# State space step: where the low part of the output weights is made, and where the transposes stand among TensorE's matmuls

## The chip, the core and the metric

The kernel runs on one core of a Trainium2 chip. The metric is the device time of one execution in microseconds (us).

## What is computed

A decoder of two layers over x of 8 sequences x 128 tokens x 512: attention, cross attention over a context, a linear layer with LoRA, then a Mamba2-like state space mixer, a second cross attention and a routed linear layer; a residual sum and a layer norm stand after each. The change touches the mixer alone, whose reference is, cut to what matters:

```python
proj = hidden_states @ in_proj_w.T
gate, xBC, dt = jnp.split(proj, [INTER, INTER + CONV_DIM], axis=-1)      # INTER = 128 heads * 64
conv = depthwise causal convolution of xBC, 4 taps, + conv_b
x, Bm, Cm = jnp.split(silu(conv), [INTER, INTER + NG * SS], axis=-1)     # NG = 8 groups, SS = 128
dA = clip(softplus(dt + dt_bias)) * A;  cs = cumsum(dA)
Lmat = where(tri, exp(cs[l] - cs[s]), 0)
Y = (einsum(Cm, Bm) * Lmat) @ (x * dt) + x * D
yg = Y * silu(gate)
rstd = rsqrt(mean(square(yg of a group)) + EPS)
out = (yg * rstd * norm_w) @ out_proj_w.T
```

## The kernel before

Products in float32 are made of three fp32r matmuls: each operand is split into a high part (a copy rounded to fp32r, made on ScalarE by `high`) and a low part (the operand less its high part). `split_products` (L214, its matmuls at L222) issues high*high, high*low and low*high for each block of 128 of the contraction.

The mixer is `state_space` (L907). The 8192 inner columns are 64 chunks of 128 (two heads), eight to a group. A function `run` (L1013) gives every engine the same order: for each group, eight steps (one chunk n each, in pairs i = 0, 1 of a loop), then a tail; the last group stands in code of its own. The order within a step is written out by hand for each engine, and semaphores tie the engines together. In step n, all 1024 tokens in two halves of 512:

- **TensorE** (L1527): `differences` of the cumulated decays (L1541) of half 0; `turn_x(0)`, four transposes of the activated x of half 0 into a bank of ring_y (L1533); then, for the next chunk n + 1, the x projection of half 0 (12 matmuls, tile m_x, after a wait for wi_lo); turn_x(1), differences(1), the x projection of half 1 and the gate projection of both halves (24 matmuls, tile m_g); at last the 32 small products decay * xdt into m_y (L1566). turn_x(half) waits for the activated x (xs_ready) and for the ring_y bank, which VectorE frees when it has made m_yg of that half of the step before.
- **ScalarE** (L1232): for each half Exp of the decays (L1235), and `tap` (L1170), the first tap of the next chunk's convolution out of the projected bank; then the high part m_woh of the chunk's 128 rows of the output weights, scaled by the norm weights (L1241, `high` at L1163), the high part m_wih of the input weights of chunk n + 2 (L1244), the Silus of xs for the next chunk (L1176) and of its gate (L1251).
- **VectorE** (L1371): for each half `hold` (L1390, the differences out of their bank), m_xdt (L1375), the mask of the decays (L1381), and the other three taps (`convolve`, L1295); then the low part m_wol of the output weights (L1399, raw_out * norm weight - m_woh in one scalar_tensor_tensor), then m_yg of both halves (L1405), which frees the banks of y.
- **GpSimd** (L1134): the low part m_wil of the input weights of chunk n + 2 (L1137, `low` at L1121), which counts wi_lo; then for each half m_yg * gate (L1143), its square (L1146) and the running sum m_squares (L1149).
- **SP** (L1094): the loads of the decays, of the input weights of chunk n + 4 (after wi_lo) and of the output weights of chunk n + 2 (after wo_lo).

The tail of a group projects the next group's B and C, adds up the squares for rstd, splits yg into high and low parts and multiplies it with the group's m_woh and m_wol. It takes m_wol only then.

Of the kernel before, what the change touches and what calls it, by code (L numbers as in the profile page):

```python
# [13 lines left out]
P = 128  # L14
# [58 lines left out]
def at(i, n=1):  # L73

    return slice(i, i + n) if isinstance(i, int) else bass.ds(i, n)


def carry(eng):

    eng.nop(nofuse=True)  # L80
# [133 lines left out]
def split_products(nc, out, left, right, first=True, last=True):  # L214

    n = len(left)
    for k in range(n):
        (lh, ll), (rh, rl) = left[k], right[k]  # L220
        for m, (a, b) in enumerate(((lh, rh), (lh, rl), (ll, rh))):
            ins = nc.tensor.matmul(out, a, b, start=first and k == 0 and m == 0,  # L222
                                   stop=last and k == n - 1 and m == 2)
    return ins
# [682 lines left out]
def state_space(nc, c, t, res, norm, parts, w_dt, dt_bias, w_chunks, w_out, w_bc, chunk_params, bc_params):  # L907
# [11 lines left out]
    with ExitStack() as s:  # L919
# [3 lines left out]
        def sem(name):  # L923
            return c.enter_context(nc.semaphore("m_" + name))
# [56 lines left out]
        raw_out_sem = [sem("raw_out0"), sem("raw_out1")]  # L981
        raw_bc_sem, bc_hi, bc_lo, bc_ready = (sem(n) for n in ("raw_bc", "bc_hi", "bc_lo", "bc_ready"))
        wi_hi, wi_lo, wo_hi, wo_lo = (sem(n) for n in ("wi_hi", "wi_lo", "wo_hi", "wo_lo"))
        tapped, conv_link, xs_ready = (sem(n) for n in ("tapped", "conv_link", "xs_ready"))
        decayed, masked = sem("decayed"), sem("masked")
        gated, squared, summed = (sem(n) for n in ("gated", "squared", "summed"))
# [45 lines left out]
        def left(n, ahead):  # L1032

            return not isinstance(n, int) or n + ahead < CHUNKS

        def col(n, k):
            return par[:, bass.ds(n * C_N + k, 1)] if not isinstance(n, int) else par[:, n * C_N + k:n * C_N + k + 1]
# [5 lines left out]
        with nc.Block() as block:  # L1043
# [61 lines left out]
            @block.gpsimd  # L1105
            def _(pool):
                nc.gpsimd.iota(rate_i, pattern=[[-1, NH]], base=-1, channel_multiplier=0).then_inc(rate_made, 1)
                nc.gpsimd.memset(diff_s[:, :], 1.0).then_inc(diff_made, 1)
                nc.gpsimd.memset(diff_l[:, :, :], 0.0).then_inc(diff_made, 1)
                nc.gpsimd.memset(squares[:, :], 0.0).then_inc(diff_made, 1)  # L1110
                for i in range(2 * PARTS):
                    pool.wait_ge(diff_made, 3 + i)

                    nc.gpsimd.affine_select(out=diff_l[:, :, :], in_=diff_l[:, :, :], compare_op=ALU.not_equal,
                                            fill=-1.0, base=-(B * (i // 2) + STRIP * (i % 2)),
                                            pattern=[[-1, B], [0, P]], channel_multiplier=1).then_inc(diff_made, 1)
                pool.wait_ge(diff_made, 3 + 2 * PARTS)
                pool.sem_inc(summed, 2)

                def low(dst, src, high_part, done):  # L1120
                    nc.gpsimd.tensor_tensor(dst, src, high_part.bitcast(F32), ALU.subtract).then_inc(done, 1)  # L1121

                def split_bc(turn):
                    for m in range(2):
                        pool.wait_ge(bc_hi, nth(turn, 2, m))
                        carry(pool)
                        low(ygl[m][:, :, :], raw_bc[:, :, m * P:(m + 1) * P], ygh[m][:, :, :], bc_lo)

                split_bc(0)
                for n in range(2):  # L1130
                    pool.wait_ge(wi_hi, n + 1)
                    low(wil[n][:, :, :], raw_in[n][:, :, :], wih[n][:, :, :], wi_lo)

                def step(g, k, ch, n, i):  # L1134
                    if left(n, 2):
                        pool.wait_ge(wi_hi, n + 3)
                        low(wil[i][:, :, :], raw_in[i][:, :, :], wih[i][:, :, :], wi_lo)  # L1137
                    for half in range(2):
                        y = yg[:, at(ch), half * H:(half + 1) * H].rearrange("p a n -> p (a n)")
                        ring_y.wait_taken(pool, y_use(g, ch, 2 + half))  # L1140
                        ring_g.wait_taken(pool, gate_use(g, ch - 1, half))
                        carry(pool)
                        nc.gpsimd.tensor_tensor(y, y, gate[:, i, half], ALU.mult).then_inc(gated, 1)  # L1143
                        pool.wait_ge(gated, n * 2 + half + 1)
                        carry(pool)
                        nc.gpsimd.tensor_tensor(gate[:, i, half], y, y, ALU.mult).then_inc(squared, 1)  # L1146
                        pool.wait_ge(squared, n * 2 + half + 1)
                        sums = squares[:, half * H:(half + 1) * H]
                        nc.gpsimd.tensor_tensor(sums, sums, gate[:, i, half], ALU.add).then_inc(summed, 1)  # L1149

                def tail(g, more):
                    if more:
                        ring_y.to_read(pool, y_use(g, 0, STATS + 1))
                        carry(pool)
                        nc.gpsimd.memset(squares[:, :], 0.0).then_inc(diff_made, 1)
                        pool.wait_ge(diff_made, g + 4 + 2 * PARTS)

                run(pool, step, tail, lambda g: split_bc(g + 1))

            @block.scalar  # L1160
            def _(act):
                def high(dst, src, done, scale=1.0):
                    nc.scalar.activation(dst, src, ACT.Copy, scale=scale).then_inc(done, 1)  # L1163
# [68 lines left out]
                def step(g, k, ch, n, i):  # L1232
                    for half in range(2):
                        ring_d.wait_taken(act, n * 2 + half)
                        nc.scalar.activation(decay[:, half], decay[:, half], ACT.Exp).then_inc(decayed, 1)  # L1235
                        if left(n, 1):
                            act.wait_ge(xs_ready, n * 2 + half + 1)
                            tap(x_place(g, ch, half), half, col(n + 1, C_TAP + 3), col(n + 1, C_BIAS))
                    act.wait_ge(raw_out_sem[i], (g * 4 + k) * 16 + 16)
                    carry(act)  # L1240
                    high(woh[:, at(ch), :].rearrange("p a n -> p (a n)"), raw_out[i][:, :], wo_hi, col(n, C_NORM))  # L1241
                    if left(n, 2):
                        act.wait_ge(raw_in_sem[i], (g * 4 + k) * 16 + 32)
                        high(wih[i][:, :, :], raw_in[i][:, :, :], wi_hi)  # L1244
                    if left(n, 1):
                        for half in range(2):
                            silu(x_place(g, ch, half), xs[:, 1 - i, half], half, xs_ready)
                        for half in range(2):
                            bank = ring_g.to_read(act, gate_use(g, ch, half), half)
                            act.wait_ge(summed, n * 2 + half + 1)  # L1250
                            nc.scalar.activation(gate[:, 1 - i, half], bank[:, :], ACT.Silu).then_inc(ring_g.freed, 1)  # L1251
# [35 lines left out]
            def _(dve):  # L1287
# [83 lines left out]
                def step(g, k, ch, n, i):  # L1371
# [21 lines left out]
                    for half in range(2):  # L1393
                        hold(half)
                        weights(half)
                        if left(n, 1):
                            convolve(x_place(g, ch, half), half, lambda k: col(n + 1, k))
                    dve.wait_ge(wo_hi, n + 1)
                    nc.vector.scalar_tensor_tensor(  # L1399
                        out=wol[:, at(ch), :].rearrange("p a n -> p (a n)"), in0=raw_out[i][:, :], scalar=col(n, C_NORM),  # L1400
                        in1=woh[:, at(ch), :].rearrange("p a n -> p (a n)").bitcast(F32),
                        op0=ALU.mult, op1=ALU.subtract).then_inc(wo_lo, 1)
                    for half in range(2):
                        bank = ring_y.to_read(dve, y_use(g, ch, 2 + half), half)
                        nc.vector.scalar_tensor_tensor(  # L1405
# [51 lines left out]

            @block.tensor
            def _(pe):
                def project(ring, use, half, high, low):  # L1460

                    bank = ring.to_fill(pe, use, half)
                    toks = slice(half * H, (half + 1) * H)
                    split_products(nc, bank[:, :], [(high[:, k], low[:, k]) for k in range(KT)],
                                   [(xh[:, k, toks], xl[:, k, toks]) for k in range(KT)]).then_inc(ring.filled, 1)

                def project_gate(use, half, i):

                    project(ring_g, use, half, wih[i][:, :, 0:P], wil[i][:, :, 0:P])

                def project_x(use, half, i):
                    project(ring_x, use, half, wih[i][:, :, P:], wil[i][:, :, P:])

                def project_bc(place, u):
                    project(place[0], place[1], u % 2, ygh[u // 2], ygl[u // 2])
# [51 lines left out]
                def step(g, k, ch, n, i):  # L1527
# [18 lines left out]

                    pe.wait_ge(diff_in, n * 64 + 64)
                    differences(0)
                    turn_x(0)
                    if left(n, 1):  # L1550
                        pe.wait_ge(wi_lo, n + 2)
                        project_x(x_place(g, ch, 0)[1], 0, 1 - i)
                    turn_x(1)
                    differences(1)
                    if left(n, 1):
# [723 lines left out]
```

## Time and profile before

| what | value |
|---|---|
| median of 3 runs (lowest, highest) | 2384.12 us (2384.04, 2386.61) |
| the profiled execution: its own time | 2386.77 us |
| its span, first to last instruction | 2385.0 us |
| TensorE matmul busy in the span | 93% |
| VectorE, ScalarE, GpSimd busy | 69%, 48%, 32% |
| mean granted TensorE clock, share of full | 0.972 |

The profile is one execution. Durations are taken from it; the time of the kernel is the median of the runs. A busy matmul row of TensorE does not mean that it is at its peak, since matmuls are pipelined and overlap. A wait is put down to the engine and line whose event came last.

### The profile page before, as it was taken

What the parts mean: (1) busy time and instruction counts of PE and PEld (TensorE: products, weight loads), DVE (VectorE), ACT (ScalarE), POOL (GpSimd) and SP (SyncE); (2) the same over time, 40 slices, a digit from 0 to 9 for tenths busy, and PEclk for the clock granted to TensorE, in tenths of its full rate; (3) what the DMA queues carried; (4) which work ended last, traced back from release to release, by engine and by line L of the source; (5) the groups of instructions that cost most, each with busy time, mean ns of one, the idle gap of its engine ahead of it and who ended that gap; (6) DMA issues with size and microseconds to landing.
All of it is one profiled execution on the core that took longest, in us unless ns stands there. A gap on an engine that the chain in (4) does not pass through costs nothing. (4 is left out here: it accounts for less than half of the span.)

```text
span 2385.0 us, 39975 instructions
## 1 busy us (share of the span) xinstructions
PE 2219.1 (93%) x12992; PEld 1786.6 (75%) x12992; DVE 1642.6 (69%) x2422; ACT 1139.7 (48%) x1639; POOL 751.4 (32%) x519
## 2 busy tenths in 40 slices
PE   7999887899999999999999999999997799999987
PEld 6777665678777777777777777777876688777766
DVE  5445667886786686687687687587596565656567
ACT  4444423564464464464464465465363155445441
POOL 0000022463373363364364275265164100000001
PEclk9999888999999999999999999999997899999988
DMA  3000102111011011011011011011010200010000
GB/s 124 9 18 0 37 22 67 47 54 36 28 54 36 27 54 36 27 54 36 27 46 44 15 54 49 14 54 40 14 46 6 92 1 10 0 40 0 1 1 36
DMA packets 39421, 80.96 MB, mean 34 GB/s; under 512 B 8712, under 2 KB 10376, under 8 KB 39368
## 3 DMA queue, kind: packets, MB, share of 16 engines
q1 hardware_dynamic: 39288, 80.01, 10.0%
q8 instruction: 31, 0.51, 0.1%
q0 software_dynamic: 80, 0.26, 0.0%
q14 instruction: 22, 0.18, 0.0%
HBM read 77.37 MB, written 2.88 MB: 34 GB/s over the span
## 5 line engine op out<-in xcount | busy, mean ns | idle before, releaser
L1295 DVE SCALAR_TENSOR_TENSOR m_conv<-m_x,m_par,m_conv 128x508 f32<-128x508 f32 (+2 forms) x384 | 284.8, 742 | 55.1 <-ACT m_conv L1170 32.8
L1235 ACT ACTIVATE m_decay<-m_decay 128x1024 f32<-128x1024 f32 x128 | 135.8, 1061 | 305.6 <-DVE m_decay L1390 305.5
L1121 POOL TENSOR_TENSOR m_wil<-m_raw_in,m_wih 128x1024 fp32r<-128x1024 f32 x64 | 152.4, 2383 | 274.4 <-ACT m_wih L1163 274.4
L1149 POOL TENSOR_TENSOR m_squares<-m_squares,m_gate 128x512 f32<-128x512 f32 x128 | 217.5, 1699 | 10.0
L222 PE MATMUL m_x<-m_x_high,m_wih 128*128 128x512 f32 x512 | 214.7, 419 | 4.4 <-DVE m_conv L1295 4.4
L1414 DVE TENSOR_TENSOR m_ygl<-m_yg,m_ygh 128x512 fp32r<-128x512 f32 x128 | 88.9, 694 | 181.6 <-ACT m_ygh L1163 180.7
L1381 DVE TENSOR_TENSOR m_decay<-m_decay,m_cb 128x1024 f32<-128x1024 f32 x128 | 163.9, 1280 | 68.8 <-ACT m_decay L1235 68.8
L1143 POOL TENSOR_TENSOR m_yg<-m_yg,m_gate 128x512 f32 (+1 forms) x128 | 172.1, 1345 | 105.9 <-DVE m_yg L1405 100.1
L222 PE MATMUL m_y<-m_woh,m_ygh 128*128 128x512 f32 x512 | 203.2, 397 | 2.1 <-DVE m_ygl L1414 1.4
L222 PE MATMUL m_x<-m_x_high,m_wil 128*128 128x512 f32 x512 | 202.1, 395 | 0.0
L222 PE MATMUL m_y<-m_wol,m_ygh 128*128 128x512 f32 x512 | 200.6, 392 | 0.0
L222 PE MATMUL m_x<-m_x_low,m_wih 128*128 128x512 f32 x512 | 200.6, 392 | 0.0
L222 PE MATMUL m_y<-m_woh,m_ygl 128*128 128x512 f32 x512 | 200.5, 392 | 0.0
L222 PE MATMUL m_g<-m_x_high,m_wih 128*128 128x512 f32 x512 | 199.3, 389 | 0.0
L222 PE MATMUL m_g<-m_x_low,m_wih 128*128 128x512 f32 x512 | 199.3, 389 | 0.0
L222 PE MATMUL m_g<-m_x_high,m_wil 128*128 128x512 f32 x512 | 199.3, 389 | 0.0
L1163 ACT ACTIVATE m_ygh<-m_yg 128x512 fp32r<-128x512 f32 x128 | 80.5, 630 | 242.1 <-PE m_y L222 234.0
L1390 DVE TENSOR_SCALAR m_decay<-m_d 128x1024 f32<-128x1024 f32 x128 | 155.3, 1213 | 5.5 <-DVE m_cb L1307 5.5
L1940 PE MATMUL c_bank<-c_km,c_qz 128*128 128x512 f32 x256 | 140.5, 633 | 2.8 <-DVE c_work L1838 2.5
L1146 POOL TENSOR_TENSOR m_gate<-m_yg 128x512 f32 (+1 forms) x128 | 133.2, 1041 | 18.9 <-POOL m_yg L1143 6.2
L1836 DVE TENSOR_REDUCE c_peak<-c_bank 128x4 f32<-128x512 f32 x128 | 88.0, 687 | 64.5 <-PE c_bank L1940 64.3
L1566 PEld LDWEIGHTS m_y<-m_decay,m_xdt 128*64 128x64 f32 x2048 | 112.0, 138 | 27.0 <-issue 27.0
(368 smaller groups left out, 5207.2 us busy)
## 6 DMA issues: line engine op xcount, KB each, us to landing
m_raw_in<-in_w_chunks SPq DMA_DIRECT2D x64, 512.0 KB, 3.3
m_raw_out<-in_w_out SPq DMA_DIRECT2D x64, 256.0 KB, 3.4
a_raw<-in_w_attn SPq DMA_DIRECT2D x4, 1024.0 KB, 9.4
m_raw_bc<-in_w_bc SPq DMA_DIRECT2D x8, 512.0 KB, 4.6
a_xin<-in_x SPq DMA_DIRECT2D x4, 512.0 KB, 3.5
res<-in_x SPq DMA_DIRECT2D x1, 2048.0 KB, 17.4
l_cin<-in_ctx SPq DMA_DIRECT2D x8, 256.0 KB, 2.8
m_diff_s<-cs_parts SPq DMA_DIRECT2D x128, 6.0 KB
```

What stands on the lines that cost most here:

```text
L222: ins = nc.tensor.matmul(out, a, b, start=first and k == 0 and m == 0, stop=last and k == n - 1 and m == 2)
L1121: nc.gpsimd.tensor_tensor(dst, src, high_part.bitcast(F32), ALU.subtract).then_inc(done, 1)
L1143: nc.gpsimd.tensor_tensor(y, y, gate[:, i, half], ALU.mult).then_inc(gated, 1)
L1146: nc.gpsimd.tensor_tensor(gate[:, i, half], y, y, ALU.mult).then_inc(squared, 1)
L1149: nc.gpsimd.tensor_tensor(sums, sums, gate[:, i, half], ALU.add).then_inc(summed, 1)
L1235: nc.scalar.activation(decay[:, half], decay[:, half], ACT.Exp).then_inc(decayed, 1)
L1295: ins = nc.vector.scalar_tensor_tensor(out=acc[:, :, d:], in0=bank[:, :, :P - d], scalar=taps(TAPS - 1 - d), in1=acc[:, :, d:], op0=ALU.mu ...
L1381: nc.vector.tensor_tensor(decay[:, half], decay[:, half], cb[:, 4 * half:4 * half + 4, :].rearrange("p b l -> p (b l)").unsqueeze(1) .to_b ...
L1390: nc.vector.tensor_scalar(decay[:, half].rearrange("p h n -> p (h n)"), bank[:, :], 0.0, None, ALU.min).then_inc(ring_d.freed, 1)
L1414: nc.vector.tensor_tensor(ygl[m][:, :, :], yg[:, 4 * m:4 * m + 4, b * P:(b + 1) * P], ygh[m][:, :, :].bitcast(F32), ALU.subtract).then_inc ...
L1566: ins = nc.tensor.matmul(bank[h * HD:(h + 1) * HD, cols], xdt[:, half, b, h * HD:(h + 1) * HD], decay[:, half, h, cols], start=True, stop= ...
L1940: nc.tensor.matmul(bank[:, :].rearrange("p (h k) -> p h k", h=M1), qz[:, r, e, j * P:(j + 1) * P], km[:, :, e, j * P:(j + 1) * P], start=T ...
```

## The change

The low part m_wol is no longer made on VectorE. ScalarE first scales raw_out in place by the norm weights, waits for that, and then copies it to m_woh without a scale; both passes count wo_hi, so that it goes up by two in a step. GpSimd subtracts m_woh from the scaled raw_out at the beginning of its step, ahead of m_wil. On TensorE, `project` takes a function `between`: the three matmuls of the first block of 128 are issued, then `between`, then the other nine. In a step that has a next chunk, turn_x(0) is that function for the x projection of half 0; before it stood ahead of the projection and of its wait for wi_lo.

```diff
 (GpSimd)        def step(g, k, ch, n, i):
+                    pool.wait_ge(wo_hi, n * 2 + 2)
+                    carry(pool)
+                    nc.gpsimd.tensor_tensor(wol[:, at(ch), :].rearrange("p a n -> p (a n)"), raw_out[i][:, :],
+                                            woh[:, at(ch), :].rearrange("p a n -> p (a n)").bitcast(F32),
+                                            ALU.subtract).then_inc(wo_lo, 1)
                     if left(n, 2):
                         pool.wait_ge(wi_hi, n + 3)
                         low(wil[i][:, :, :], raw_in[i][:, :, :], wih[i][:, :, :], wi_lo)
...
 (ScalarE)           act.wait_ge(raw_out_sem[i], (g * 4 + k) * 16 + 16)
                     carry(act)
-                    high(woh[:, at(ch), :].rearrange("p a n -> p (a n)"), raw_out[i][:, :], wo_hi, col(n, C_NORM))
+                    nc.scalar.activation(raw_out[i][:, :], raw_out[i][:, :], ACT.Copy, scale=col(n, C_NORM)).then_inc(wo_hi, 1)
+                    act.wait_ge(wo_hi, n * 2 + 1)
+                    carry(act)
+                    high(woh[:, at(ch), :].rearrange("p a n -> p (a n)"), raw_out[i][:, :], wo_hi)
...
 (VectorE)
-                    dve.wait_ge(wo_hi, n + 1)
-                    nc.vector.scalar_tensor_tensor(
-                        out=wol[:, at(ch), :].rearrange("p a n -> p (a n)"), in0=raw_out[i][:, :], scalar=col(n, C_NORM),
-                        in1=woh[:, at(ch), :].rearrange("p a n -> p (a n)").bitcast(F32),
-                        op0=ALU.mult, op1=ALU.subtract).then_inc(wo_lo, 1)
...
 (TensorE)
+                    if between:
+                        split_products(nc, bank[:, :], left[:1], right[:1], last=False)
+                        between()
+                        split_products(nc, bank[:, :], left[1:], right[1:], first=False).then_inc(ring.filled, 1)
+                    else:
+                        split_products(nc, bank[:, :], left, right).then_inc(ring.filled, 1)
...
                     differences(0)
-                    turn_x(0)
                     if left(n, 1):
                         pe.wait_ge(wi_lo, n + 2)
-                        project_x(x_place(g, ch, 0)[1], 0, 1 - i)
+                        project_x(x_place(g, ch, 0)[1], 0, 1 - i, lambda: turn_x(0))
+                    else:
+                        turn_x(0)
                     turn_x(1)
                     differences(1)
```

## Rows read from the trace of the kernel before

**Rows 1.** Windows of one step each: usual, first of a group, last group.

```profile
core 0: us, PE busy (x) PEld busy (x) DVE busy (x) ACT busy (x) POOL busy (x), PEclk, DMA share, GB/s
1250.06:1265.42 15.36, 14.79 (x94) 11.66 (x92) 13.36 (x16) 9.81 (x13) 10.64 (x7) 1.00 0.16 53
1340.15:1354.88 14.73, 14.73 (x94) 11.66 (x94) 12.43 (x14) 8.77 (x11) 4.21 (x3) 1.00 0.01 2
1749.56:1765.36 15.80, 14.79 (x95) 11.67 (x94) 14.39 (x16) 9.82 (x13) 10.57 (x8) 1.00 0.15 51
```

**Rows 2.** Grouped lines: busy us, mean ns, idle before and its releasers.

```profile
L1399 DVE SCALAR_TENSOR_TENSOR m_wol<-m_raw_out,m_par,m_woh 128x512 f32 (+1 forms) x64 | 117.3, 1832 | 0.0
...
L1533 PE MATMUL m_y<-ident,m_xs 128*128 128x128 f32 x512 | 80.1, 279 | 36.6 <-DVE m_yg L1405 34.8 <-DVE m_cb L1307 1.7
```

**Rows 3.** Timeline, TensorE, the step from 1250.06: start us, us, instruction, [idle before].

```profile
1250.06 0.39 PE L1541 MATMUL m_d<-m_diff_l,m_diff_s 27*128 27x512 bf16 x2
...
1251.03 0.66 PE L1533 MATMUL m_y<-ident,m_xs 128*128 128x128 f32 x4 [0.57 <-DVE m_yg L1405]
1251.44 0.47 PE L222 MATMUL m_x<-m_x_high,m_wih 128*128 128x512 f32 x1
...
1254.04 0.39 PE L222 MATMUL m_x<-m_x_high,m_wil 128*128 128x512 f32 x1
...
1254.27 0.60 PE L1533 MATMUL m_y<-ident,m_xs 128*128 128x128 f32 x4
1254.80 0.39 PE L1541 MATMUL m_d<-m_diff_l,m_diff_s 27*128 27x512 bf16 x2
```

**Rows 4.** Timeline, ScalarE, the same step.

```profile
1248.62 1.15 ACT L1176 ACTIVATE m_xs<-m_conv 128x512 f32<-128x512 f32 x2
...
1252.80 1.06 ACT L1235 ACTIVATE m_decay<-m_decay 128x1024 f32<-128x1024 f32 x1 [0.75 <-DVE m_decay L1390]
1254.73 0.78 ACT L1170 ACTIVATE m_conv<-m_x,m_par 128x512 f32<-128x512 f32 x1 [0.88 <-PE m_x L222]
...
1261.01 0.71 ACT L1163 ACTIVATE m_woh<-m_raw_out,m_par 128x512 f32 x1
1261.62 1.05 ACT L1163 ACTIVATE m_wih<-m_raw_in 128x1024 fp32r<-128x1024 f32 x1
```

**Rows 5.** Timeline, GpSimd, the same step and the end of the one before.

```profile
1247.39 2.38 POOL L1121 TENSOR_TENSOR m_wil<-m_raw_in,m_wih 128x1024 fp32r<-128x1024 f32 x1 [2.66 <-ACT m_wih L1163]
1251.35 1.30 POOL L1143 TENSOR_TENSOR m_yg<-m_yg,m_gate 128x512 f32 x1 [1.59 <-DVE m_yg L1405]
...
1253.92 2.34 POOL L1149 TENSOR_TENSOR m_squares<-m_squares,m_gate 128x512 f32<-128x512 f32 x1
...
1262.75 2.38 POOL L1121 TENSOR_TENSOR m_wil<-m_raw_in,m_wih 128x1024 fp32r<-128x1024 f32 x1 [2.69 <-ACT m_wih L1163]
```

**Rows 6.** Timeline, VectorE, the same step and the end of the one before.

```profile
1248.47 1.84 DVE L1399 SCALAR_TENSOR_TENSOR m_wol<-m_raw_out,m_par,m_woh 128x512 f32 x1
1250.23 0.73 DVE L1405 SCALAR_TENSOR_TENSOR m_yg<-m_xs,m_par,m_y 128x512 f32 x1
...
1253.89 1.23 DVE L1381 TENSOR_TENSOR m_decay<-m_decay,m_cb 128x1024 f32<-128x1024 f32 x1 [0.53 <-ACT m_decay L1235]
1255.69 0.75 DVE L1295 SCALAR_TENSOR_TENSOR m_conv<-m_x,m_par,m_conv 128x508 f32<-128x508 f32 x1 [0.58 <-ACT m_conv L1170]
```

**Rows 7.** Timeline: ScalarE after its own result, before the steps; GpSimd between two groups.

```profile
421.68 0.63 ACT L1176 ACTIVATE m_decay<-m_conv 128x512 f32<-128x512 f32 x1 [5.98 <-DVE m_conv L1295]
422.42 0.78 ACT L1170 ACTIVATE m_conv<-m_x,m_par 128x512 f32<-128x512 f32 x1
...
612.54 2.52 POOL L1121 TENSOR_TENSOR m_ygl<-m_raw_bc,m_ygh 128x512 fp32r<-128x512 f32 x2 [44.73 <-ACT m_ygh L1163]
```

**Rows 8.** Timeline, GpSimd and VectorE, a step of the last group.

```profile
1737.99 1.27 POOL L1149 TENSOR_TENSOR m_squares<-m_squares,m_gate 128x512 f32<-128x512 f32 x1
...
1738.02 2.33 DVE L1381 TENSOR_TENSOR m_decay<-m_decay,m_cb 128x1024 f32<-128x1024 f32 x1 [0.53 <-ACT m_decay L1235]
1740.27 0.73 DVE L1295 SCALAR_TENSOR_TENSOR m_conv<-m_x,m_par,m_conv 128x508 f32<-128x508 f32 x1
```

More of the change, by code:

```diff
@@ L1459, in _, with project, project_x @@
             def _(pe):
-                def project(ring, use, half, high, low):
+                def project(ring, use, half, high, low, between=None):
                     bank = ring.to_fill(pe, use, half)
                     toks = slice(half * H, (half + 1) * H)
-                    split_products(nc, bank[:, :], [(high[:, k], low[:, k]) for k in range(KT)],
-                                   [(xh[:, k, toks], xl[:, k, toks]) for k in range(KT)]).then_inc(ring.filled, 1)
+                    left, right = ([(a[:, k], b[:, k]) for k in range(KT)] for a, b in ((high, low), (xh[:, :, toks], xl[:, :, toks])))
+                    if between:
[4 more added lines that the diff above has]
+                        split_products(nc, bank[:, :], left, right).then_inc(ring.filled, 1)
                 def project_gate(use, half, i):
                     project(ring_g, use, half, wih[i][:, :, 0:P], wil[i][:, :, 0:P])
-                def project_x(use, half, i):
-                    project(ring_x, use, half, wih[i][:, :, P:], wil[i][:, :, P:])
+                def project_x(use, half, i, between=None):
+                    project(ring_x, use, half, wih[i][:, :, P:], wil[i][:, :, P:], between)
                 def project_bc(place, u):
```

## The prediction, made before the changed kernel ran

> **What bounds the kernel now.** I read the steps of the state space stage first, since the change touches nothing else: a table of windows, one step each. A usual step takes 15.36 us, of which TensorE's matmuls are busy for 14.79; the first step of a group takes 14.73 and is busy for all of it [rows 1]. So TensorE is the bound of the stage, but in seven of each eight steps it stands still for some 0.6 us. Next the grouped lines, to see who ends that wait: the transposes of L1533 wait 34.8 us in all for VectorE's m_yg, and the neighbouring row shows m_wol on VectorE at a mean of 1.83 us, 64 times [rows 2]. Then the four engines' instructions of one step in order of time, to see why m_yg is late.
>
> They close a circle. Call x0 the twelve matmuls of the x projection's first half, and W the end of m_wil on GpSimd. The last matmul of x0 starts at 1254.04 [rows 3]; through tap, convolution, hold, Exp and the second tap it leads to ScalarE's m_woh at 1261.01 [rows 4], 6.97 later. From there over m_wih to the end of m_wil, 1262.75 + 2.38 = 1265.13 [rows 5], are 4.12. From the step's own W, 1247.39 + 2.38 = 1249.77, to 1254.04 are 4.27 [rows 3, 5]: in these, VectorE's m_wol, which began at 1248.47, ends only at 1250.31, 0.54 after W; then m_yg runs (1250.23, 0.73), frees the bank, and the transposes start at 1251.03 and x0 at 1251.44 [rows 3, 6]. The sum 6.97 + 4.12 + 4.27 is 15.36, the step of the table. That m_wol takes 1.84 where m_yg, of the same size, takes 0.73 I read as VectorE held until GpSimd's m_wil is done. So the change removes a link of the circle that sets the step; the question is what closes the circle afterwards.
>
> **The change part by part.** Within a step the clock was full (PEclk 1.00 in all three windows) [rows 1], so no term for it.
>
> *Removed on VectorE.* m_wol goes, so m_yg can start as soon as its y products are there, and the wait of 0.57 at L1533 [rows 3] goes with it. Alone this would be worth the difference of the first two windows, 15.36 - 14.73 = 0.63 a step.
>
> *Added on ScalarE.* A scaling pass over raw_out, in place, and a wait for its own result; the copy to m_woh then has no scale. The pass is priced as today's m_woh, 0.71 [rows 4]; the copy as a 128x512 pass without a per-partition scale, 0.63 [rows 7]. The gap between them, h1, is not in the trace. Nearest is ScalarE's tap after its own Silu, 422.42 against 421.68 + 0.63, 0.11 [rows 7]; far end is GpSimd's m_yg product, which starts at 1251.35, 0.39 after VectorE's m_yg ended at 1250.96 [rows 5, 6]: there two semaphores and addresses come behind the wait. Here one wait and one address do: I take 0.20, between the two. Queued behind it on ScalarE are m_wih, the Silus and the next Exp. The two Silus of xs, from 1248.62 [rows 4], come some 0.8 later; the transposes need them, but those move back by more. The Exp at 1252.80 had 0.75 idle before it [rows 4], which about covers the delay; without that cover it would cost up to 0.1 a step.
>
> *Added on GpSimd.* The subtraction for m_wol stands ahead of the one for m_wil, on the chain to W. Its price is there in the same shape: two subtractions 128x512 into fp32r take 2.52, so 1.26 for one [rows 7], and m_wil keeps 2.38 [rows 5]. The handover h2 from ScalarE is at least 0.08 (m_wih ends at 1262.67, m_wil starts at 1262.75) [rows 4, 5] and at most the 0.39 above; its addresses vary with the chunk, so I take 0.25. While GpSimd subtracts, ScalarE makes m_wih, so that copy lies beside it. From m_woh's old start to W there are now 0.71 + 0.20 + 0.63 + 0.25 + 1.26 + 2.38 = 5.43 in place of 4.12.
>
> The Trainium skill, GPSIMD Engine Reference, section "Performance versus the Vector engine", gives elementwise tensor_tensor on GpSimd 1.96 times VectorE's time. By that an estimate for the new subtraction would be 1.96 x 0.73 = 1.43, 0.17 a step more, and the sum below some 10 us higher; the row of this trace (1.73 times) is used.
>
> *Moved on TensorE.* In a step with a next chunk, the wait for m_wil now comes directly behind the differences, x0's first three matmuls follow, and the four transposes stand between the third and the fourth. Their old wait for the bank is then long over. But they no longer fill time ahead of x0: from W to the last matmul of x0 there are a handover h3, the 2.60 that x0 takes (1251.44 to 1254.04), and the transposes. Those cost 0.41 in front (1251.03 to 1251.44) and 0.53 in midstream (1254.27 to 1254.80) [rows 3]; I take 0.48. h3 is at least 0.07 (m_yg's end to the transposes) [rows 3, 6], at most 0.39 again; the check of the x bank comes behind the wait, so 0.20. Sum: 0.20 + 2.60 + 0.48 = 3.28 in place of 4.27. What waits behind the new wait on TensorE is the whole rest of the step.
>
> *Queues.* The loads on SP wait for the same counts as before. m_raw_out's is released earlier, m_raw_in's some 1.3 later, behind which m_raw_out's stands; each buffer is read again only two steps later, so both cost nothing. The last chunk has no next projection and keeps its order; GpSimd's subtraction there takes the place of VectorE's, at most its 1.8 us [rows 2] either way, taken as nothing.
>
> *Sum.* 6.97 + 5.43 + 3.28 = 15.68 against 15.36: 0.32 more a step. The first step of a group is as before, as its m_wil is ready long ahead; seven steps in eight groups wait: 56 x 0.32 = 17.9 us. In the last group of the kernel before, three steps look like the third window, 15.80 [rows 1], for a reason below that the new order does not share: -1.3. The profiled execution took 2386.77, which gives 2403.4; it stood 2.65 over the median of the runs shown, so against that median I say 2401.
>
> With every handover at its short end and the transposes at 0.41 the circle is 15.22, with every one at its long end 16.25: -0.14 to +0.89 a step.
>
> **The rivals.**
>
> *The port decides, not the projection.* In the last group m_squares on GpSimd started at 1737.99, VectorE's mask at 1738.02, and the mask took 2.33 in place of 1.23; the convolution behind it started at 1740.27, 1.01 after m_squares' end at 1739.26 [rows 8]. In the usual step the mask starts first (1253.89 against 1253.92) and m_squares stretches to 2.34 instead [rows 5, 6], which harms nobody. With GpSimd's three products starting directly behind the later W, and the mask held back by ScalarE's later Exp, GpSimd comes first every time. Then from W: 2.57 to m_squares (1251.35 to 1253.92), 1.27, 1.01, then 5.32 from the convolution (1255.69) to m_woh (1261.01), then 5.43: 15.60. It decides only when the handovers are short, since h3 is not in it: with h1 and h2 at 0.11 and 0.08 it gives 15.34 and holds the step there. That is 2382; with handovers in between 2382 to 2390. The Trainium skill, SBUF — State Buffer, section "Who interferes with whom", says that a VectorE instruction with two SBUF inputs and a GpSimd instruction that reads SBUF exclude each other for a whole instruction, the second one waiting; these rows agree.
>
> *Faster: m_wil is not late.* TensorE could start x0 0.3 after the differences. W is now 0.29 ahead of the differences of the next step (1265.13 against 1265.42, where the first window ends), so with h3 there is half a microsecond to spare. If the added 1.31 fell below that, nothing would replace the removed wait, and 56 x 0.63 = 35 us would come off: 2349. For it speaks only that VectorE has room; against it that the scaling, the copy and the subtraction have their prices in rows, 0.71 + 0.63 + 1.26, and that GpSimd is in order.
>
> *All handovers long.* At 0.39 each the step is near 16.2 and the kernel near 2430; likely in none of the three alone, so little.
>
> **How the numbers follow.** About 0.2% (4.8 us) is what a measurement of this kernel can tell from no change. The projection waiting for m_wil by the sum, 2391 to 2416: 0.64. Longer handovers than that: 0.09. Port and short handovers, 2382 to 2390: 0.19, of which 0.02 lies over 2389. m_wil in time, wholly or in part: 0.08. So slower 0.75, same 0.17, faster 0.08. The range 2384 to 2416 leaves out the long handovers, the faster case and the lowest of the port case, some 0.2. The likeliest case's own range is 2391 to 2416.
>
> **What would show it.** Right: TensorE idles before m_x L222 with m_wil on GpSimd as the releaser, about 1 us a step; the wait of L1533 for m_yg is gone; windows of usual steps near 15.7, of first steps still 14.7; m_wol on GpSimd at 1.26; 0.9 between the starts of scaling and copy; masks of about 2.2 us on VectorE. Wrong: steps near 15.3 with masks of 2.2 and no idle time before m_x (the port); steps near 14.8 (m_wil in time); a fallen PEclk in the stage, which I give no term.

## The result and the profile after

| kernel | median of 5 runs (lowest, highest) | ratio to before (95% interval) |
|---|---|---|
| before | 2384.69 us (2384.04, 2389.09) | |
| after | 2399.55 us (2397.04, 2399.83) | 1.0054 (1.0043 to 1.0065) |

The change costs 14.9 us. Executions of one kernel differ here by up to some 6 us, in part already ahead of the steps, which begin between 427.6 and 431.6 us in the profiled executions; so the length of single steps is read beside the totals.

The profiled execution of the changed kernel took 2399.55 us with a span of 2397.8, 12.8 longer than the span before. First I cut both spans at the same places, each at the first differences of a step, into five stretches: ahead of the steps, the first group, the six groups behind it, the last group up to its second-last step, the rest. These are the windows of the kernel before, with the columns of [rows 1]:

```profile
0.00:428.94 428.94, 365.54 (x2200) 301.87 (x2201) 248.74 (x459) 166.10 (x271) 31.61 (x32) 0.94 0.12 41
428.94:613.24 184.30, 177.40 (x1009) 141.94 (x1008) 137.40 (x175) 97.57 (x128) 88.21 (x60) 1.00 0.12 38
613.24:1703.64 1090.40, 1063.93 (x6049) 851.65 (x6049) 812.96 (x1032) 568.32 (x731) 524.29 (x354) 1.00 0.11 38
1703.64:1796.79 93.15, 88.60 (x554) 69.97 (x554) 84.34 (x89) 56.92 (x70) 55.21 (x36) 1.00 0.12 39
1796.79:2385.00 588.21, 523.60 (x3186) 421.19 (x3184) 359.14 (x669) 250.81 (x441) 52.09 (x38) 0.93 0.06 19
```

And of the changed kernel, with three single steps behind them (usual, first of a group, last group):

```profile
core 0: us, PE busy (x) PEld busy (x) DVE busy (x) ACT busy (x) POOL busy (x), PEclk, DMA share, GB/s
0.00:428.49 428.49, 366.18 (x2200) 303.68 (x2201) 249.13 (x459) 166.30 (x271) 31.62 (x32) 0.94 0.13 41
428.49:616.22 187.73, 179.41 (x1009) 142.93 (x1009) 129.63 (x167) 102.69 (x136) 97.27 (x68) 0.99 0.11 38
616.22:1718.13 1101.91, 1066.39 (x6050) 851.14 (x6050) 771.25 (x984) 598.94 (x779) 579.15 (x402) 1.00 0.11 38
1718.13:1810.71 92.58, 88.98 (x554) 69.93 (x554) 74.53 (x84) 60.25 (x75) 61.91 (x42) 1.00 0.13 41
1810.71:2397.80 587.09, 523.22 (x3186) 420.59 (x3184) 355.85 (x665) 252.56 (x444) 55.15 (x41) 0.93 0.05 19
646.65:662.30 15.65, 14.84 (x94) 11.65 (x93) 12.64 (x15) 10.44 (x15) 11.79 (x9) 1.00 0.16 52
616.22:630.99 14.77, 14.77 (x94) 11.65 (x94) 11.50 (x14) 8.61 (x11) 4.42 (x4) 1.00 0.01 2
1748.86:1764.42 15.56, 14.83 (x94) 11.66 (x93) 12.54 (x15) 10.34 (x13) 11.67 (x9) 1.00 0.15 52
```

The differences are -0.45, +3.43, +11.51, -0.57 and -1.12 us: nearly all of it lies in the full groups, +1.92 each, and the first group has more than its share. In a usual step TensorE is busy for 14.84 of 15.65 us, where it was 14.79 of 15.36 [rows 1]: it stands still for longer, and at a full clock. The grouped lines (as in [rows 2]) say at which instruction:

```profile
L222 PE MATMUL m_x<-m_x_high,m_wih 128*128 128x512 f32 x512 | 220.9, 431 | 49.2 <-POOL m_wil L1122 44.8 <-DVE m_conv L1304 4.4
L1542 PE MATMUL m_y<-ident,m_xs 128*128 128x128 f32 x512 | 77.2, 273 | 0.9 <-DVE m_cb L1316 0.9
```

The transposes, which waited 34.8 us for VectorE's m_yg [rows 2], now wait for it no more; the x projection waits 44.8 us for GpSimd's m_wil. One wait has been removed and a longer one has come. The timelines of one step show the way to it, first TensorE and ScalarE:

```profile
1260.17 0.39 PE L1550 MATMUL m_d<-m_diff_l,m_diff_s 27*128 27x512 bf16 x2
1261.37 0.49 PE L222 MATMUL m_x<-m_x_high,m_wih 128*128 128x512 f32 x1 [0.80 <-POOL m_wil L1122]
...
1262.16 0.60 PE L1542 MATMUL m_y<-ident,m_xs 128*128 128x128 f32 x4
...
1264.44 0.39 PE L222 MATMUL m_x<-m_x_high,m_wil 128*128 128x512 f32 x1
...
1255.76 0.71 ACT L1247 ACTIVATE m_raw_out<-m_raw_out,m_par 128x512 f32<-128x512 f32 x1
1256.65 0.63 ACT L1169 ACTIVATE m_woh<-m_raw_out 128x512 f32 x1 [0.18 <-ACT m_raw_out L1247]
1257.19 1.05 ACT L1169 ACTIVATE m_wih<-m_raw_in 128x1024 fp32r<-128x1024 f32 x1
...
1265.14 0.78 ACT L1176 ACTIVATE m_conv<-m_x,m_par 128x512 f32<-128x512 f32 x1 [1.09 <-PE m_x L222]
...
1271.40 0.71 ACT L1247 ACTIVATE m_raw_out<-m_raw_out,m_par 128x512 f32<-128x512 f32 x1
```

Then GpSimd and VectorE in the same step:

```profile
1257.56 1.29 POOL L1138 TENSOR_TENSOR m_wol<-m_raw_out,m_woh 128x512 f32 x1 [3.43 <-ACT m_woh L1169]
1258.81 2.36 POOL L1122 TENSOR_TENSOR m_wil<-m_raw_in,m_wih 128x1024 fp32r<-128x1024 f32 x1
...
1263.69 1.29 POOL L1155 TENSOR_TENSOR m_squares<-m_squares,m_gate 128x512 f32<-128x512 f32 x1
...
1259.68 1.47 DVE L1409 SCALAR_TENSOR_TENSOR m_yg<-m_xs,m_par,m_y 128x512 f32 x2 [1.02 <-PE m_y L1576]
...
1264.08 1.98 DVE L1390 TENSOR_TENSOR m_decay<-m_decay,m_cb 128x1024 f32<-128x1024 f32 x1 [0.48 <-ACT m_decay L1241]
1266.10 2.51 DVE L1304 SCALAR_TENSOR_TENSOR m_conv<-m_x,m_par,m_conv 128x508 f32<-128x508 f32 x3
```

Read the circle off. The scaling starts at 1255.76, m_wil ends at 1258.81 + 2.36 = 1261.17: 5.41. x0 starts 0.20 later, and its last matmul stands at 1264.44: 3.27 from the end of m_wil. From there to the next scaling, 1271.40, are 6.96. The sum is 15.64, the distance of the two scalings and the length of the steps (15.62 to 15.68). VectorE, which was the late engine, now waits 1.02 us for TensorE ahead of m_yg. On GpSimd nothing lies idle between m_wol and m_wil: the second starts 1.25 after the first.

### The profile page after: what moved, and what is told of

Read it like the earlier page. It is cut to its first block and busy times, and to the rows that moved or that the text cites. A ratio compares the mean times of both kernels' runs of the same rounds, so it can differ in the third digit from the quotient of the medians.

```text
span 2397.8 us, 40167 instructions
## 1 busy us (share of the span) xinstructions
PE 2224.2 (93%) x12992; PEld 1788.3 (75%) x12992; DVE 1580.4 (66%) x2358; ACT 1180.7 (49%) x1703; POOL 825.1 (34%) x583
## 5 line engine op out<-in xcount | busy, mean ns | idle before, releaser
L222 PE MATMUL m_x<-m_x_high,m_wih 128*128 128x512 f32 x512 | 220.9, 431 | 49.2 <-POOL m_wil L1122 44.8
L1390 DVE TENSOR_TENSOR m_decay<-m_decay,m_cb 128x1024 f32<-128x1024 f32 x128 | 198.0, 1547 | 67.1 <-ACT m_decay L1241 67.1
L1149 POOL TENSOR_TENSOR m_yg<-m_yg,m_gate 128x512 f32 (+1 forms) x128 | 220.5, 1722 | 1.9 <-DVE m_yg L1409 1.9
L1138 POOL TENSOR_TENSOR m_wol<-m_raw_out,m_woh 128x512 f32 (+1 forms) x64 | 82.7, 1292 | 316.5 <-ACT m_woh L1169 316.5
L1155 POOL TENSOR_TENSOR m_squares<-m_squares,m_gate 128x512 f32<-128x512 f32 x128 | 166.4, 1300 | 10.0
L222 PEld LDWEIGHTS m_x<-m_x_high,m_wih 128*128 128x128 f32 x512 | 96.6, 189 | 95.7 <-issue 74.9
```

The source lines that it names most:

```text
L1138: nc.gpsimd.tensor_tensor(wol[:, at(ch), :].rearrange("p a n -> p (a n)"), raw_out[i][:, :], woh[:, at(ch), :].rearrange("p a n -> p (a n) ...
L1390: nc.vector.tensor_tensor(decay[:, half], decay[:, half], cb[:, 4 * half:4 * half + 4, :].rearrange("p b l -> p (b l)").unsqueeze(1) .to_b ...
```

## The experiments

The theory: the step is set by the circle over m_wil, and each thing that the change puts between ScalarE's tap and the end of m_wil (scaling, handover, m_wol) adds to it. The rival, the port's circle of the prediction: GpSimd's m_squares, starting ahead of VectorE's mask and holding it, sets the step, and m_wil is only the last of several to come. A second question is which half of the change costs: m_wol's new place, or that of the transposes. Every kernel was timed beside the kernel before on the same chip, whose medians there were 2386.4 to 2386.7 us. The single windows shown have the columns of the table above.

**Transposes alone.** The kernel before with the change's TensorE part only.

```diff
 (before)
-                    turn_x(0)
                     if left(n, 1):
                         pe.wait_ge(wi_lo, n + 2)
-                        project_x(x_place(g, ch, 0)[1], 0, 1 - i)
+                        project_x(x_place(g, ch, 0)[1], 0, 1 - i, lambda: turn_x(0))
+                    else:
+                        turn_x(0)
```

> The kernel before with the transposes inside the x projection and nothing else; m_wol stays on VectorE. Theory: the projection need not wait for m_yg any more, m_wil is there in time, and the step falls to VectorE's own circle of 14.8 or TensorE's 14.73: 56 x -0.55, about 2353 us. Rival (transposes amid the matmuls cost by themselves, 0.5 a step): 2384 to 2412. Rival (GpSimd's sum comes ahead of the mask in every step): steps of 15.9, about 2412.

Measured: 2356.93 us, ratio 0.9871 (0.9855 to 0.9888). Some 2353 were expected. The steps fell as expected, to 14.77 to 14.80, but not in the last group, where five still took 15.4 to 15.8. A usual step is TensorE's own work, without a gap:

```profile
637.78:652.56 14.78, 14.78 (x95) 11.66 (x94) 13.36 (x16) 9.81 (x13) 10.65 (x7) 1.00 0.16 55
```

So VectorE's long m_wol was not in itself the trouble. The transposes that waited for it stood ahead of the x projection, which did not need it.

**m_wol alone.** The changed kernel with the transposes back in front.

```diff
 (after)
+                    turn_x(0)
                     if left(n, 1):
                         pe.wait_ge(wi_lo, n + 2)
-                        project_x(x_place(g, ch, 0)[1], 0, 1 - i, lambda: turn_x(0))
-                    else:
-                        turn_x(0)
+                        project_x(x_place(g, ch, 0)[1], 0, 1 - i)
```

> The changed kernel with the transposes back ahead of the x projection's wait; the work moved to ScalarE and GpSimd stays. Theory (the x projection waits for m_wil; GpSimd's products and VectorE's mask are a second circle close behind): from m_wil to the projection's last matmul there are 2.6 us instead of 3.07, so that circle falls from 15.64 to 15.17, and the second one, 15.5, takes over: 56 steps x -0.13, about 2392 us, with masks still near 2 us and no idle time of VectorE for the tap. Rival (the projection's circle alone): 15.17 a step, about 2373. Rival (the shared port sets the step already): no change, 2399 to 2400.

Measured: 2388.22 us, ratio 1.0011 (1.0002 to 1.0021), 4 us under the 2392 expected. The profiled execution took 2392.3 and its usual steps are the 15.5 of the theory; what the shorter executions saved is not shown. A step, then the timelines of VectorE and GpSimd in it:

```profile
646.23:661.76 15.53, 15.04 (x94) 11.69 (x92) 12.43 (x15) 10.48 (x14) 11.80 (x9) 1.00 0.16 52
```

```profile
650.46 1.97 DVE L1390 TENSOR_TENSOR m_decay<-m_decay,m_cb 128x1024 f32<-128x1024 f32 x1 [1.52 <-ACT m_decay L1241]
652.36 0.73 DVE L1304 SCALAR_TENSOR_TENSOR m_conv<-m_x,m_par,m_conv 128x508 f32<-128x508 f32 x1
...
650.07 1.28 POOL L1155 TENSOR_TENSOR m_squares<-m_squares,m_gate 128x512 f32<-128x512 f32 x1
```

The transposes fill TensorE's wait for m_wil again, so x0 takes 2.62 from its first to its last matmul in place of 3.07, and the circle over x0 would be 0.20 + 2.62 + 6.96 + 5.39 = 15.17. The steps are 15.5: the mask starts behind m_squares and lasts 1.97, and the convolution starts on its end, 652.36, which is 1.01 after the end of m_squares (650.07 + 1.28), the price of [rows 8]. That is the port's circle. So it is there, close behind the other, and holds as soon as the first is shortened. The two parts of the change do not add up: one alone gives -29.8 us, the other alone +1.5, both together +14.9. Transposes in front cost next to nothing while m_wil is late, since they fill the wait; in midstream they cost next to nothing while it is in time (14.78 a step). The change makes m_wil late and puts them in midstream.

**m_wil ahead of m_wol on GpSimd.** The changed kernel, two blocks swapped.

```diff
 (after, GpSimd step)
-                    pool.wait_ge(wo_hi, n * 2 + 2)
-                    carry(pool)
-                    nc.gpsimd.tensor_tensor(wol[:, at(ch), :]...
                     if left(n, 2):
                         pool.wait_ge(wi_hi, n + 3)
                         low(wil[i][:, :, :], raw_in[i][:, :, :], wih[i][:, :, :], wi_lo)
+                    pool.wait_ge(wo_hi, n * 2 + 2)
+                    carry(pool)
+                    nc.gpsimd.tensor_tensor(wol[:, at(ch), :]...
```

> The changed kernel with GpSimd making m_wil ahead of m_wol. Theory: m_wil's end comes 0.47 us earlier after the scaling (the copy to m_wih hides no subtraction any more), the circle is 15.17, the port's circle 14.9: 56 x -0.47, about 2373 us. Rival (GpSimd's added busy time is what costs, wherever it stands): no change, 2399.

Measured: 2372.2 us, ratio 0.9938 (0.9922 to 0.9955), as expected, with steps of 15.13 to 15.21. m_wil still comes last, but later than the differences by less:

```profile
659.26 0.49 PE L222 MATMUL m_x<-m_x_high,m_wih 128*128 128x512 f32 x1 [0.32 <-POOL m_wil L1122]
```

In this step m_wil ends 4.92 after the start of the scaling (654.14 to 659.06), where it was 5.41; with 0.20, 3.07 and 6.96 as before the circle is 15.15. m_wol is off it, and what is left ahead of m_wil is the scaling and the copies on ScalarE. Half a microsecond a step, by the order of two blocks on GpSimd: -14.5 us against its own before, where the change has +14.9.

**No wait of ScalarE for itself.** The changed kernel; m_woh is copied out of raw_out with the scale, as before, and the scaling pass stands behind it, so that ScalarE no longer waits for its own result.

```diff
 (after, ScalarE)
-                    nc.scalar.activation(raw_out[i][:, :], raw_out[i][:, :], ACT.Copy, scale=col(n, C_NORM)).then_inc(wo_hi, 1)
-                    act.wait_ge(wo_hi, n * 2 + 1)
-                    carry(act)
-                    high(woh[:, at(ch), :].rearrange("p a n -> p (a n)"), raw_out[i][:, :], wo_hi)
+                    high(woh[:, at(ch), :].rearrange("p a n -> p (a n)"), raw_out[i][:, :], wo_hi, col(n, C_NORM))
+                    nc.scalar.activation(raw_out[i][:, :], raw_out[i][:, :], ACT.Copy, scale=col(n, C_NORM)).then_inc(wo_hi, 1)
```

> The changed kernel with m_woh copied straight from raw_out with the scale, and the scaling pass in place behind it, so that ScalarE doesn't wait for its own result; the same passes, one of them 0.08 longer. Theory: the wait is a link of the circle, GpSimd's subtraction can start 0.2 us earlier, both circles shrink by it: steps of 15.44, about 2388 us. Rival (ScalarE's passes hide beside GpSimd's work, the wait costs nothing): 2399.

Measured: 2390.3 us (2387.75 to 2392.65), ratio 1.0015 (1.0005 to 1.0024), usual steps of 15.42 to 15.48, where 15.44 was expected. The handover h1 and what the order of the two passes costs at their ends are some 0.2 us of each step, and go straight into the sum.

**m_wih first on ScalarE, in the kernel before.** Nothing of the change; two blocks swapped, so that the copy which m_wil needs comes ahead of m_woh.

```diff
 (before, ScalarE)
-                    high(woh[:, at(ch), :].rearrange("p a n -> p (a n)"), raw_out[i][:, :], wo_hi, col(n, C_NORM))
                     if left(n, 2):
                         act.wait_ge(raw_in_sem[i], (g * 4 + k) * 16 + 32)
                         high(wih[i][:, :, :], raw_in[i][:, :, :], wi_hi)
+                    act.wait_ge(raw_out_sem[i], (g * 4 + k) * 16 + 16)
+                    carry(act)
+                    high(woh[:, at(ch), :].rearrange("p a n -> p (a n)"), raw_out[i][:, :], wo_hi, col(n, C_NORM))
```

> The kernel before with ScalarE making m_wih ahead of m_woh; nothing moves between engines. Theory: m_wil ends 0.61 us earlier, VectorE's m_wol is held until then as before, and the circle of the kernel before falls from 15.36 to 14.75, about TensorE's own 14.73: 56 x -0.6, about 2350 us. Rival (VectorE's own sum of work, not GpSimd's end, sets m_yg): 2380 to 2384.

Measured: 2351.36 us, ratio 0.985 (0.9834 to 0.9867), usual steps of 14.75 to 14.78, with no idle time of TensorE in them. This opens the circle of before with no new work at all.

**Both: m_wih first, and the transposes of the change, on the kernel before.** The edits of the first experiment and of the one just above together.

> The kernel before with both the transposes inside the projection and m_wih ahead of m_woh on ScalarE. Theory: each of the two alone brings the step to TensorE's own 14.76, so together they bring almost nothing more, 14.75 a step and 2349 to 2353 us; only the last group's four steps of 15.2, where GpSimd comes ahead of the mask, may get shorter. Rival (the gains add, as each took away 0.6 of its own): 2320.

Measured: 2350.71 us, ratio 0.985 (0.9834 to 0.9867), steps of 14.77. It is the fastest median, but not to be told from m_wih first alone: TensorE has no gap left to take in the full groups. Of the last group's three steps of 15.2 one is left.

**The changed kernel with both producers first.** m_wih ahead of the scaling on ScalarE, m_wil ahead of m_wol on GpSimd (the swaps shown above, on the changed kernel).

> The changed kernel with ScalarE making m_wih ahead of the scaling and GpSimd making m_wil ahead of m_wol; the transposes stay inside the projection. Theory: m_wil ends 3.5 us after the second tap instead of 5.4, so the projection's circle falls to 13.8 and is no bound any more; the port's circle runs over m_wol, which follows m_wil on GpSimd, and gives 14.9: masks of about 2 us, no idle time of TensorE for m_wil, 56 x -0.75, about 2358 us. If the port were no bound, TensorE's 14.77: about 2351. Rival (the added passes cost in themselves): over 2375.

Measured: 2351.32 us, ratio 0.9852 (0.9835 to 0.9868). This is a miss: I had expected 2358, from a circle of some 14.9 with long masks; 2351 is what I had given for TensorE's own step. Three steps, two of the first group and one of the second:

```profile
475.20:490.06 14.86, 14.86 (x94) 11.58 (x93) 11.75 (x15) 10.34 (x14) 11.76 (x9) 1.00 0.18 55
490.06:504.90 14.84, 14.84 (x94) 11.58 (x92) 11.79 (x15) 10.30 (x14) 11.76 (x9) 1.00 0.17 55
...
638.44:653.21 14.77, 14.77 (x95) 11.66 (x94) 11.79 (x15) 10.26 (x14) 11.68 (x9) 1.00 0.18 55
```

The masks took 1.33, not 2. In the first group, which starts with no lead, steps are 14.85 and m_wil ends 0.06 after the differences begin, step after step. In each later full group the tail gives m_wil a lead of 0.85 us over the differences of the second step, and it falls to 0.46 in the third and then by some 0.1 a step to 0.02 in the eighth; meanwhile the steps are TensorE's own 14.77. So a longer circle is there, but eight steps are too few for it to show. Rows of GpSimd, VectorE and ScalarE in the step of the second group:

```profile
635.59 2.39 POOL L1122 TENSOR_TENSOR m_wil<-m_raw_in,m_wih 128x1024 fp32r<-128x1024 f32 x1 [2.64 <-ACT m_wih L1169]
641.74 1.28 POOL L1155 TENSOR_TENSOR m_squares<-m_squares,m_gate 128x512 f32<-128x512 f32 x1
...
642.77 1.33 DVE L1390 TENSOR_TENSOR m_decay<-m_decay,m_cb 128x1024 f32<-128x1024 f32 x1 [1.63 <-ACT m_decay L1241]
644.02 2.50 DVE L1304 SCALAR_TENSOR_TENSOR m_conv<-m_x,m_par,m_conv 128x508 f32<-128x508 f32 x3
...
649.32 1.05 ACT L1169 ACTIVATE m_wih<-m_raw_in 128x1024 fp32r<-128x1024 f32 x1
...
650.45 2.39 POOL L1122 TENSOR_TENSOR m_wil<-m_raw_in,m_wih 128x1024 fp32r<-128x1024 f32 x1 [2.63 <-ACT m_wih L1169]
```

They close without TensorE: 6.15 from m_wil to m_squares, 2.28 to the convolution, which again starts 1.00 after the end of m_squares, 5.30 to m_wih, 1.13 to the next m_wil. The sum is 14.86. So the rows fit the port's circle of the size expected. The mask is short because it starts only 0.25 before m_squares ends. But a mask of 1.23 would let the convolution start just 0.1 sooner, so a circle over ScalarE and VectorE alone stands close behind, and no run separates the two.

**The port by itself.** GpSimd's squares and their running sum cut to the first 8 of 512 columns, once on the kernel of the second experiment, once on the changed one. These two kernels leave most tokens out of the sum of squares, so the normalisation of those tokens is left out of their computation.

```diff
 (GpSimd step)
-                        nc.gpsimd.tensor_tensor(gate[:, i, half], y, y, ALU.mult).then_inc(squared, 1)
+                        nc.gpsimd.tensor_tensor(gate[:, i, half, 0:8], y[:, 0:8], y[:, 0:8], ALU.mult).then_inc(squared, 1)
                         pool.wait_ge(squared, n * 2 + half + 1)
-                        sums = squares[:, half * H:(half + 1) * H]
-                        nc.gpsimd.tensor_tensor(sums, sums, gate[:, i, half], ALU.add).then_inc(summed, 1)
+                        sums = squares[:, half * H:half * H + 8]
+                        nc.gpsimd.tensor_tensor(sums, sums, gate[:, i, half, 0:8], ALU.add).then_inc(summed, 1)
```

> The run with the transposes in front, and GpSimd's squares and sums (m_gate, m_squares) cut to their first 8 of 512 columns; the rest of both is left out, so the normalisation misses most tokens. Theory (with the transposes in front, GpSimd's sum ahead of VectorE's mask sets the step of 15.5): without that sum the mask is held little, and the step falls to the projection's circle, 15.17: 56 x -0.33, about 2370 us. Rival (something else than the port sets 15.5): no change, 2388 to 2390.

Measured: 2369.27 us, ratio 0.992 (0.9904 to 0.9937). A step, and its mask from VectorE's timeline:

```profile
644.67:659.85 15.18, 14.96 (x96) 11.68 (x94) 12.01 (x15) 10.44 (x14) 7.77 (x9) 1.00 0.17 53
```

```profile
648.56 1.47 DVE L1390 TENSOR_TENSOR m_decay<-m_decay,m_cb 128x1024 f32<-128x1024 f32 x1 [1.19 <-ACT m_decay L1241]
```

With the sums out of the way the mask falls from 1.97 to 1.47 and the step from 15.5 to 15.18, where the other circle was worked out to hold it: 15.17. The 0.24 that the mask still has over 1.23 fits GpSimd's m_yg product, which runs until 648.95.

> The changed kernel with GpSimd's squares and sums cut to their first 8 of 512 columns, the rest left out. Theory (the projection's wait for m_wil sets the step, the port stands 0.1 us behind): masks get shorter, but the step stays at 15.6, 2396 to 2400 us. Rival (the port sets it): 15.2 or less, under 2378.

Measured: 2392.72 us, ratio 1.003 (1.002 to 1.0039). A step, and its mask and convolution from VectorE's timeline:

```profile
645.85:661.50 15.65, 14.84 (x94) 11.65 (x93) 12.12 (x15) 10.45 (x15) 7.79 (x9) 1.00 0.15 52
```

```profile
649.75 1.48 DVE L1390 TENSOR_TENSOR m_decay<-m_decay,m_cb 128x1024 f32<-128x1024 f32 x1 [0.47 <-ACT m_decay L1241]
651.79 1.63 DVE L1304 SCALAR_TENSOR_TENSOR m_conv<-m_x,m_par,m_conv 128x508 f32<-128x508 f32 x2 [0.56 <-ACT m_conv L1176]
```

In the changed kernel the same cut shortens the mask by 0.5 and the step by nothing: the convolution now waits 0.56 for ScalarE's tap. So the port does not hold these steps; the projection waiting for m_wil does. The total is some 3 us below the 2396 to 2400 that I expected, and that miss is not in the steps: of 7.7 us between the two spans (2397.8 and 2390.1) some 6.4 come behind the start of the second-last step. There TensorE's first product with the sums waits 3.15 us for m_squares, where it waited 8.14.

## Why the prediction was right, and which terms were off

**The mechanism and its sum held.** The wait moved from L1533's transposes to the x projection, with m_wil as its releaser. The circle was forecast at 6.97 + 5.43 + 3.28 = 15.68 and measured at 6.96 + 5.41 + 3.27 = 15.64. The unknown handovers came near the values taken between their bounds: h1 0.18 for 0.20, h2 0.28 for 0.25 (the copy ends at 1257.28, m_wol starts at 1257.56), h3 0.20 for 0.20. GpSimd's subtraction held its queue for 1.25 and lasted 1.29, for 1.26; m_wil took 2.36 for 2.38; the transposes in midstream cost 0.47 for 0.48 (x0 takes 3.07, before 2.60). The first step of a group stayed nearly as it was, 14.77 for 14.73, but for the first group (below). The wait was 0.80 by the row for the 1 us forecast.

The Trainium skill, GPSIMD Engine Reference, section "Performance versus the Vector engine", gives GpSimd's elementwise tensor_tensor as 1.96 times VectorE's time. Here m_wol takes 1.29, so the measurement decides against the estimate of 1.43. But that estimate multiplied the 0.73 of m_yg, which is an instruction of another kind with one operand in PSUM. VectorE's own subtractions of this size are at the end of a group, in the changed kernel at a mean of 0.695:

```profile
L1418 DVE TENSOR_TENSOR m_ygl<-m_yg,m_ygh 128x512 fp32r<-128x512 f32 x128 | 88.9, 695 | 181.2 <-ACT m_ygh L1169 180.4
```

Against them m_wol takes 1.86 times as long, and m_wil, 2.36, against a mask of the same size that is not held, 1.23 [rows 6], 1.92 times.

**The port's circle is there, as the rival said.** It was forecast at 15.60 a step with the handovers taken; it stands at 15.5 where it decides. In the changed kernel m_squares starts first (1263.69 against 1264.08) and the mask takes 1.98 (2.2 was forecast), yet the convolution starts at 1266.10, 0.18 after the tap's end (1265.14 + 0.78), the distance of [rows 4, 6]; 1.01 behind the end of m_squares it would have been 1265.99. So the tap and not the mask holds it, by 0.1 us, and the run of the changed kernel with small sums shows it by taking the port away. That it decides only with short handovers needs a second condition beside it: it decides too when x0 gets shorter, as with the transposes in front. The Trainium skill, SBUF — State Buffer, section "Who interferes with whom", says that a VectorE instruction with two SBUF inputs and a GpSimd instruction that reads SBUF exclude each other. The mask of 1.97 behind m_squares, against 1.47 with the small sums and 1.23 where nothing holds it, agrees.

One reading behind a rival was loose: the half microsecond to spare in the case that m_wil is not late is 0.59 less h3, so 0.39 at the h3 taken; the added 1.31 is far over either.

**The terms that missed** lie for the most part outside the usual step. Against the forecast sum of 16.6 us between the profiled executions, 12.8 were measured:

- *Clock.* I gave it no term. In the second step of the first group, ahead of which no tail of a group gives m_wil a lead, m_wil is latest of all, and TensorE falls to half its clock. The window of that step of the changed kernel and of its pieces, then TensorE's wait in it from the timeline:

```profile
444.35:463.04 18.69, 16.34 (x95) 12.81 (x94) 12.10 (x16) 12.03 (x16) 13.27 (x10) 0.91 0.14 44
...
444.35:446.90 2.55, 0.39 (x4) 0.09 (x2) 2.51 (x4) 2.54 (x5) 2.55 (x3) 0.99 0.00 0
446.90:448.50 1.60, 1.41 (x3) 1.05 (x4) 0.00 (x0) 1.58 (x3) 1.45 (x2) 0.50 0.31 41
448.50:450.30 1.80, 1.80 (x8) 1.58 (x7) 0.58 (x1) 1.28 (x2) 1.72 (x2) 0.51 0.90 352
450.30:452.00 1.70, 1.70 (x10) 1.35 (x9) 1.46 (x2) 0.00 (x0) 1.70 (x2) 1.00 0.14 52
```

```profile
447.09 0.79 PE L222 MATMUL m_x<-m_x_high,m_wih 128*128 128x512 f32 x1 [2.35 <-POOL m_wil L1122]
```

  From 446.90 to 450.30 the granted clock is half. Of the 18.69 us, TensorE's own step is 14.77 and the wait 2.35, which leaves 1.57 for the clock, an estimate. The step took 16.24 in the kernel before, so it alone is 2.45 longer, where 0.32 was forecast. The first step of this group went the other way, 15.86 for 16.50, as it did with the transposes alone (15.85); it was forecast to stay. Together the first group cost 3.43 where 2.24 was forecast.
- *Full groups.* 7 x 0.32 = 2.24 was forecast for each, 1.92 measured: the step is 0.04 shorter than the sum, in six groups 1.9 us.
- *The last group.* Forecast +0.94 (2.24 - 1.3), measured -0.57 up to its second-last step. Before, it had four long steps (15.80, 15.80, 15.84 and 15.59), of which I had counted three; after, the last two before that cut took 15.50 and 15.12, not 15.68.
- *Ahead of the steps and behind them.* Taken as nothing: -0.45 and -1.12. What shortened these is not shown by any run; the first lies within the 4 us by which the start of the steps differs between the profiled executions.

Together these make -3.8 us. The misses partly cancel, which is luck, so the total is closer than the terms; the one that went upward, the clock, was named ahead only as a sign that would speak against the forecast, and not priced.

## What to carry to other kernels

A wait's releaser names only the link that came last; what sets a step that repeats is the whole closed circle over the engines, and an edit is priced by what it adds to that circle, producer by producer, in the order of each engine's queue. Here work was taken off the engine that was named late and put onto the producer of what the bound engine needs first; swapping two blocks on ScalarE, so that this producer's input comes first, gives -1.5% with no new work. And two parts of a change can be worth the opposite of their sum: try each alone.

## What the runs showed of the hardware

TensorE's clock fell to its lower level (0.50, which is 1.2 of 2.4 GHz) inside the stage that had run at 1.00 throughout. It did so in the second step of the first group in four kernels, where the wait for m_wil there was 2.35 (the changed kernel, and the same with small sums), 2.15 (no wait of ScalarE for itself) and 1.88 us (m_wil ahead of m_wol); each shows 0.91 over that step. In the kernel before, where the wait was 1.45, and with the transposes in front, where the waits were 0.70 and 0.30, it stayed at 1.00. In the changed kernel it came back within the step, at 450.3, when matmuls had run from 447.09 without a gap.

Where GpSimd's m_squares was ahead of VectorE's mask and nothing else held the convolution, the convolution started 1.00 to 1.01 after the end of m_squares, whether the mask showed 1.33 (both producers first), 1.97 (transposes in front) or 2.33 us ([rows 8]).

A subtraction of 128x512 on GpSimd lasts 1.29 us but the next instruction there starts 1.25 after it began. A circle that is longer than TensorE's own step (14.86 against 14.77) did not show in groups that begin with a lead of 0.85 us.
